# Attention of a pre-norm layer moved from elementwise products to 32x32 products on TensorE

## The chip, the cores and the metric

One Trainium2 chip, the same program on 8 cores, each with its own 512 tokens and all of the weights. A core has TensorE (PE), VectorE (DVE), ScalarE (ACT), GpSimd (POOL) and SyncE (SP), each working through its own instructions in order; semaphores tie them together. The metric is device microseconds of the slowest core, the median over runs.

## The reference, cut to what matters

`h`, `H` are heads of the same token `s`: the attention is over the 16 heads of one token, a 16x16 score matrix for each token, not over the sequence.

```python
x = x + _L0_attn_ref(_layernorm(x), W_qkv, W_out, b_out)
x = x + _L0_ffn_ref(_layernorm(x), gate_w, W1, W2, W3, Ws1, Ws2, Ws3)

qkv = (x @ W_qkv).reshape(b, s, 3, 16, 16)
scores = jnp.einsum('bshd,bsHd->bshH', q, k) / jnp.sqrt(jnp.float32(16))
w = jax.nn.softmax(scores, axis=-1)
attn = jnp.einsum('bshH,bsHd->bshd', w, v).reshape(b, s, 256)
return attn @ W_out + b_out
```

The second part is a mixture of experts: a router picks 4 of 16 experts (176 wide) from 2 of 4 groups, `g = silu(h1) * h3 * combine`, and a shared expert 352 wide is added without a weight. x is (4, 1024, 256); everything is float32.

## The kernel before, in words

**Tiles.** A core's 512 tokens are four tiles of 128, token on partition. Each tile goes through norm 1, queries/keys/values, attention, output projection and residual, norm 2, router, and the expert layer. The 3168 rows of the experts are packed into seven groups (five of 512, one of 384, one of 224), so there are 28 ticks k = 7t + group. A tick is `up(k, 0)` and `up(k, 1)` (h1 and h3), `silu(k)`, `gated(k)`, `g_transposed(k)`, `g_split(k)`, `g_rest(k)` and `down(k)`.

**Precision.** Every large product is three float32r products, hi x hi, hi x lo and lo x hi. Weights come in 43 pieces of at most 512 columns: ScalarE rounds a piece into `w_hi`, and the remainder `w_lo` is made on GpSimd (22 pieces of 512 columns), on VectorE (12) or on TensorE (9, `split_piece` at L1202, two float32 and one float32r product, copied out by ScalarE, `lo_out`, L295).

**Attention before.** Elementwise: `product` (L726 on VectorE, L560 on GpSimd) multiplies four heads by all sixteen, 1024 columns, and `reduced` (L746) sums over 16; eight of each for a tile, four for the scores and four for the output. Tile 0 has a form of its own (`first_product` L762, `first_reduced`, `first_joined`, and `first_summed` on TensorE, L1212). Between them `maximum`, `shift`, `softmax_exp`, `denominator`, `inverse_denominator` and `divide`.

**Ticks before.** For 16 ticks ScalarE weights the activations by `comb` (`weighted`, L345), so that VectorE has one product for `gated` (L880); in the others VectorE does it by spans of one expert (L883). For 16 ticks `g_rest` runs on GpSimd (L590), with a copy by ScalarE ahead of it (L356); otherwise on VectorE (L887).

**Order.** The order on each engine is written out by hand: the lists at the end of each engine's block. TensorE (L1222 to L1378) spreads the attention of tiles 1 to 3 over the ticks of the tile before. SP's queue (L274 to L280) has x of tile 0, three pieces of weights, x of tiles 1 to 3 (L277), then the other weights.

```python
for n, (lp, rp) in enumerate(((0, 0), (0, 1), (1, 0))):
    for k in range(KD):
        last = mm(to, left(lp, k), right(rp, k), start=(n == 0 and k == 0), stop=(n == 2 and k == KD - 1))
```

Of the kernel before, what the change touches and what calls it, by code (L numbers as in the profile page):

```python
# [19 lines left out]
F32 = mybir.dt.float32  # L20
# [13 lines left out]
BANK = 512  # L34

# [66 lines left out]
FIRST_REDUCED = 4  # L102


def on_pool(t, n):
    return n in ON_POOL.get(t, ())


def products(t, n, pool):

    done = [(u, m) for u in range(1, t + 1) for m in range(2 * PARTS) if (u, m) <= (t, n)]
    return sum(on_pool(u, m) == pool for u, m in done)


def reductions(t, n):

    return FIRST_REDUCED // 2 * (1 + n // PARTS) if t == 0 else FIRST_REDUCED + 2 * PARTS * (t - 1) + n + 1


def buffer_before(t, n):  # L120

    pool = on_pool(t, n)
    for u in range(1, t + 1):
        for m in range(2 * PARTS):
            if on_pool(u, m) == pool and products(u, m, pool) == products(t, n, pool) - 2:
                return reductions(u, m)
    return 0


def build(nc, x, weights, b_out, out):  # L130
    with ExitStack() as ctx:
# [3 lines left out]
        def ps(name):  # L135
            return ctx.enter_context(nc.psum_tensor(name, [P, BANK], F32))

        def sem(name):
            return ctx.enter_context(nc.semaphore(name))


# [5 lines left out]
        neg_ident = sb("neg_ident", [P, P], F32R)  # L147

# [3 lines left out]
        xn = [sb(f"xn{i}", [P, D]) for i in range(2)]  # L152
        nt = [sb(f"nt{i}", [P, 2, KD * P], F32R) for i in range(2)]
        xt = [sb(f"xt{i}", [P, 2, KD * P], F32R) for i in range(2)]
        qk = [sb(f"qk{t}", [P, 2 * D]) for t in range(TILES)]
        vt = [sb(f"vt{t}", [P, D]) for t in range(TILES)]
        prod = [sb(f"prod{i}", [P, PROD]) for i in range(2)]
        pool_prod = [sb(f"pool_prod{i}", [P, PROD]) for i in range(2)]
        score, att = sb("score", [P, D]), sb("att", [P, D])
        top, den, rden = sb("top", [P, HEADS]), sb("den", [P, HEADS]), sb("rden", [P, HEADS])  # L160
        stats, mv = sb("stats", [P, 2 * TILES, 6]), sb("mv", [P, 2 * TILES, 2])
        var, rstd = sb("var", [P, 2 * TILES]), sb("rstd", [P, 2 * TILES])
        neg_half = sb("neg_half", [P, 1])
# [3 lines left out]
        comb = [sb(f"comb{i}", [P, E]) for i in range(2)]  # L167
        hold = sb("hold", [P, 1])

        act_g = sb("act_g", [P, 4 * BANK])  # L170
        act_h = [act_g[:, i * BANK:(i + 1) * BANK] for i in range(2)]
        g = [act_g[:, (2 + i) * BANK:(3 + i) * BANK] for i in range(2)]

        wide_prod = act_g[:, :2 * PROD]
        gt = sb("gt", [P, BANK])
# [3 lines left out]
        assert 2 * BANK <= AT_WO  # L179

        h1, h3 = [ps(f"h1_{i}") for i in range(2)], [ps(f"h3_{i}") for i in range(2)]
        gps, y, pa, pb = ps("gps"), ps("y"), ps("pa"), ps("pb")

        consts, bias_in = sem("consts"), sem("bias_in")
        load_in = [sem(f"load_in{i}") for i in range(LOADS)]
        piece_hi, piece_ps = sem("piece_hi"), sem("piece_ps")
        piece_lo_v, piece_lo_p, piece_lo_a = sem("piece_lo_v"), sem("piece_lo_p"), sem("piece_lo_a")
        first_v, first_p, first_sum = sem("first_v"), sem("first_p"), sem("first_sum")
# [6 lines left out]
        prod_v, prod_p, red_done = sem("prod_v"), sem("prod_p"), sem("red_done")  # L195
        top_done, shifted, exp_done = sem("top_done"), sem("shifted"), sem("exp_done")
        den_done, rden_done, att_done = sem("den_done"), sem("rden_done"), sem("att_done")
# [5 lines left out]
        weighted_done, g_done = sem("weighted_done"), sem("g_done")  # L203
        gt_ps, gt_sb, ghi_done = sem("gt_ps"), sem("gt_sb"), sem("ghi_done")
        glo_v, glo_p = sem("glo_v"), sem("glo_p")
# [20 lines left out]
        def wait_split(eng, until):  # L226

            on_vector, on_tensor = (sum(k in of for k in range(until)) for of in (LO_ON_VECTOR, LO_ON_TENSOR))
            at_least(eng, piece_lo_v, on_vector)
            at_least(eng, piece_lo_a, on_tensor)  # L230
            at_least(eng, piece_lo_p, until - on_vector - on_tensor)

        def piece_bank(k):

            return (gps, y)[sum(j in LO_ON_TENSOR for j in range(k)) % 2]

        def first_part(n, eng):

            i = n % PARTS
            terms = slice(i * 4, (i + 1) * 4)  # L240
            if n < PARTS:
                left = qk[0][:, :D].rearrange("p (a s) -> p a s", s=HD)[:, :, None, terms]
                right = qk[0][:, D:].rearrange("p (b s) -> p b s", s=HD)[:, None, :, terms]
            else:
                left = score[:].rearrange("p (a s) -> p a s", s=HEADS)[:, :, None, terms]
                right = vt[0][:].rearrange("p (b s) -> p b s", s=HEADS)[:, None, :, terms]
            if i < 2:
                to = prod[i][:].rearrange("p (s a b) -> p a b s", s=4, a=HEADS)
            else:
                to = wide_prod.rearrange("p (a b s) -> p a b s", a=HEADS, b=HEADS)[:, :, :, (i - 2) * 4:(i - 1) * 4]  # L250
            shape = [P, HEADS, HEADS, 4]
            return eng.tensor_tensor(to, left.broadcast_to(shape), right.broadcast_to(shape), ALU.mult)

        def wait_products(eng, t, n):

            at_least(eng, first_v, 2 * PARTS - 2)
            at_least(eng, first_p, 2)
            at_least(eng, prod_v, products(t, n, False))
            at_least(eng, prod_p, products(t, n, True))

        def wait_g_lo(eng, ticks):

            on_pool_too = sum(k in GLO_ON_POOL for k in range(ticks))
            at_least(eng, glo_v, ticks - on_pool_too)
            at_least(eng, glo_p, on_pool_too)
# [4 lines left out]
        def _(sp):  # L270
# [16 lines left out]
        def _(act):  # L287
# [19 lines left out]
            def queries_keys_out(t):  # L307
                act.wait_ge(qk_ps, t + 1)
                copy(qk[t][:], h1[t % 2][:], ACT.Copy).then_inc(qk_sb, 1)
# [54 lines left out]
            def g_split(k):  # L364
# [3 lines left out]
                if k < 2:  # L368
                    act.wait_ge(v_ps, TILES)
# [1048 lines left out]
```

## Time and profile before

| | |
|---|---|
| median of 3 runs | 206.8 us (206.6 to 206.82) |
| profiled execution, slowest core (5) | span 210.5 us; no time beside the span is given for it |
| spans of all cores | 199.2 to 210.5 us |
| PE busy | 175.3 us (83%), 915 products and 915 weight loads |
| DVE busy | 155.8 us (74%), 276 |
| ACT busy | 98.8 us (47%), 211 |
| POOL busy | 110.2 us (52%), 79 |
| HBM read | 11.49 MB |

How to read it: the span goes from the first to the last instruction. Products are pipelined, so a busy PE is not a PE at its peak; what a product costs in a row of products is the distance from start to start. The granted clock is a share of TensorE's 2.4 GHz.

### The profile page before, as it was taken

The numbers are of one execution on the slowest core, as the hardware profiler recorded it, in microseconds if no ns is written. First come the engines' busy times: TensorE is split into PE (matmuls) and PEld (weight loads), VectorE is DVE, ScalarE is ACT, GpSimd is POOL, SyncE is SP. The second block draws the span as 40 slices with busy tenths as digits, with TensorE's granted clock in tenths as the row PEclk, the third lists the DMA queues.
The fourth block names the chain that finished last, engine by engine and source line by source line (L and its number), as shares of the span: only waits on it lengthen the run. The fifth ranks groups of instructions, "written<-read, shape, count | busy, mean of one in ns | idle before, by whom it ended". The sixth has DMA issues, their size and how long they took to land. (4 is left out here: it accounts for less than half of the span.)

```text
span 210.5 us, 2824 instructions; the slowest of 8 cores (199.2 to 210.5 us)
## 1 busy us (share of the span) xinstructions
PE 175.3 (83%) x915; PEld 149.5 (71%) x915; DVE 155.8 (74%) x276; ACT 98.8 (47%) x211; POOL 110.2 (52%) x79
## 2 busy tenths in 40 slices
PE   0384968488916999799789997997999999999995
PEld 0253657333805889798678897885899998889994
DVE  2299999999999899997987979999835335322341
ACT  4259168058725775545255374343352365125430
POOL 3469969966891488964952655394033210012200
PEclk9999999979985988888868888888888888888888
DMA  6999999700000000000000000000000000000000
GB/s 107 228 336 309 288 309 324 277 9 3 0 0 0 0 3 0 0 5 0 2 0 24 1 5 0 0 0 3 0 0 25 5 0 0 0 0 28 0 0 25
DMA packets 4781, 12.18 MB, mean 58 GB/s; under 512 B 640, under 2 KB 1920, under 8 KB 4768
## 3 DMA queue, kind: packets, MB, share of 16 engines
q1 hardware_dynamic: 4720, 11.88, 18.5%
q0 software_dynamic: 48, 0.13, 0.4%
q8 instruction: 7, 0.11, 0.2%
q14 instruction: 6, 0.05, 0.1%
HBM read 11.49 MB, written 0.52 MB: 57 GB/s over the span
## 5 line engine op out<-in xcount | busy, mean ns | idle before, releaser
L1093 PE MATMUL h<-w_hi,xt 128*128 128x512 f32 (+2 forms) x224 | 71.3, 419 | 9.3 <-DVE w_lo L677 5.9
L1093 PEld LDWEIGHTS h<-w_hi,xt 128*128 128x128 f32 x224 | 44.8, 221 | 15.4 <-DVE w_lo L677 6.3
L595 POOL TENSOR_TENSOR w_lo<-gt,w_hi 128x512 fp32r<-128x512 f32 (+2 forms) x16 | 20.0, 1252 | 48.0 <-ACT w_hi L371 48.0
L535 POOL TENSOR_TENSOR w_lo<-loaded,w_hi 128x512 fp32r<-128x512 f32 x22 | 36.0, 1660 | 7.6 <-ACT w_hi L293 7.6
L1093 PE MATMUL h<-w_lo,xt 128*128 128x512 f32 (+2 forms) x112 | 36.0, 407 | 0.0
L1198 PE MATMUL y<-w_hi 128*128 128x256 f32 (+1 forms) x100 | 31.9, 319 | 0.0
L1198 PE MATMUL y<-w_lo,w_hi 128*128 128x256 f32 (+1 forms) x100 | 30.6, 306 | 0.0
L1198 PE MATMUL y<-w_hi,w_lo 128*128 128x256 f32 (+1 forms) x100 | 30.5, 305 | 0.0
L293 ACT ACTIVATE w_hi<-loaded 128x512 fp32r<-128x512 f32 (+3 forms) x43 | 24.6, 616 | 8.8 <-DMA loaded<-weights 8.6
L1093 PEld LDWEIGHTS h<-w_lo,xt 128*128 128x128 f32 x112 | 23.7, 219 | 3.7
L371 ACT ACTIVATE w_hi<-gps 128x512 fp32r<-128x512 f32 (+2 forms) x28 | 15.4, 549 | 17.2 <-PE gps L1181 11.0
L883 DVE SCALAR_TENSOR_TENSOR act_g<-act_g,comb,h 128x176 f32<-128x176 f32 (+10 forms) x38 | 10.8, 340 | 16.4 <-PE gps L1181 12.2
L1198 PEld LDWEIGHTS y<-w_hi 128*128 128x128 f32 (+1 forms) x100 | 22.2, 222 | 0.5
L1198 PEld LDWEIGHTS y<-w_lo,w_hi 128*128 128x128 f32 (+1 forms) x100 | 22.2, 222 | 0.4
L343 ACT ACTIVATE act_g<-h 128x512 f32<-128x512 f32 (+2 forms) x28 | 15.0, 549 | 15.8 <-PE h L1093 11.1
L1198 PEld LDWEIGHTS y<-w_hi,w_lo 128*128 128x128 f32 (+1 forms) x100 | 22.2, 222 | 0.0
L353 ACT ACTIVATE act_g<-act_g,comb 128x176 f32<-128x176 f32 (+10 forms) x50 | 16.1, 398 | 10.6 <-DVE comb L867 10.5
L574 POOL TENSOR_TENSOR pool_prod<-score,vt 128x1024 f32<-128x1024 f32 x8 | 18.9, 2371 | 2.7 <-DVE att L759 1.4
L362 ACT ACTIVATE gt<-gps 128x512 f32<-128x512 f32 (+2 forms) x16 | 9.0, 563 | 23.2 <-PE gps L1181 21.7
L1181 PE MATMUL gps<-ident,act_g 128*128 128x128 f32 (+1 forms) x100 | 18.2, 308 | 0.3 <-DVE w_lo L891 0.3
L677 DVE TENSOR_TENSOR w_lo<-loaded,w_hi 128x512 fp32r<-128x512 f32 (+2 forms) x12 | 14.6, 1217 | 4.1 <-ACT w_hi L293 4.1
L574 POOL TENSOR_TENSOR pool_prod<-qk 128x1024 f32<-128x1024 f32 x7 | 17.1, 2448 | 0.0
(106 smaller groups left out, 288.6 us busy)
## 6 DMA issues: line engine op xcount, KB each, us to landing
loaded<-weights SPq DMA_DIRECT2D x18, 512.0 KB, 16.7
loaded<-weights SPq DMA_DIRECT2D x4, 256.0 KB, 6.7
out<-xs SPq DMA_DIRECT2D x4, 128.0 KB, 1.7
xs<-x SPq DMA_DIRECT2D x1, 384.0 KB, 8.5
loaded<-weights SPq DMA_DIRECT2D x1, 192.0 KB, 17.2
xs<-x SPq DMA_DIRECT2D x1, 128.0 KB, 2.7
bias<-b_out POOLq DMA_DIRECT2D x1, 128.0 KB, 6.7
loaded<-weights SPq DMA_DIRECT2D x1, 128.0 KB, 20.2
```

Source lines behind the costliest of these rows:

```text
L293: copy(w_hi[:, piece_cols(k)], unsplit(k), ACT.Copy).then_inc(piece_hi, 1)
L343: copy(act_h[k % 2][:, :n], h1[k % 2][:, :n], ACT.Silu).then_inc(silu_done, 1)
L353: last = copy(cols, cols, ACT.Copy, scale=comb[t % 2][:, e:e + 1])
L371: copy(g_hi[k % 2][:r, :n], gps[:r, :n], ACT.Copy).then_inc(ghi_done, 1)
L535: tt(w_lo[:, piece_cols(k)], unsplit(k), w_hi[:, piece_cols(k)].bitcast(F32), ALU.subtract).then_inc(piece_lo_p, 1)
L574: tt(pool_prod[index % 2].rearrange("p (g h d) -> p g h d", g=QUAD, h=HEADS), left.rearrange("p (h d) -> p h d", h=QUAD)[:, :, None, :].br ...
L595: tt(g_lo[k % 2][:r, :n], gt[:r, :n], g_hi[k % 2][:r, :n].bitcast(F32), ALU.subtract).then_inc(glo_p, 1)
L677: vec.tensor_tensor(w_lo[:, piece_cols(k)], unsplit(k), w_hi[:, piece_cols(k)].bitcast(F32), ALU.subtract).then_inc(piece_lo_v, 1)
L883: last = vec.scalar_tensor_tensor(g[k % 2][:, c0:c1], act_h[k % 2][:, c0:c1], comb[t % 2][:, e:e + 1], h3[k % 2][:, c0:c1], ALU.mult, ALU. ...
L1093: last = mm(to, left(lp, k), right(rp, k), start=(n == 0 and k == 0), stop=(n == 2 and k == KD - 1))
L1181: last = nc.tensor.transpose(gps[:r, j * P:(j + 1) * P], g[k % 2][:, j * r:(j + 1) * r], ident[:])
L1198: last = mm(y[:, :D], gp[k % 2][:r, rows], wp[:r, w], start=(grp == 0 and j == 0 and m == 0), stop=(grp == GROUPS - 1 and j == c - 1 and m ...
```

## The change

Every instruction of the elementwise attention goes, with its buffers, and with it the special form of tile 0. In its place q, k and v of a tile are copied (ScalarE) into rows of 32 columns for each head, 16 of them the head's, two a mask (for q and k) or a column of ones (for v), the rest zero. VectorE transposes blocks of 32x32, so that a partition quarter holds 32 tokens and the products of two tokens at once are 32x32x32. TensorE does 64 such float32 products (16 pairs by 4 quarters) in each of `dots`, `v_grouped` and `attended`, for each tile; successive ones lie in different quarters. The mask adds -1e30 between different tokens of a pair; the ones give the denominator.

```diff
+GROUP = 2
+PAD = GROUP * HEADS
+PAIRS = PAD // GROUP
-LO_ON_VECTOR = {1, 2, 5, 15, 18, 31, 32, 33, 34, 37, 39, 42}
-LO_ON_TENSOR = {3, 4, 10, 12, 20, 22, 23, 27, 28}
-GLO_ON_POOL = {4, 5, 6, 7, 8, 9, 10, 11, 13, 14, 15, 17, 18, 21, 22, 23}
-WEIGHTED_ON_SCALAR = {0, 1, 2, 3, 4, 6, 8, 9, 10, 11, 12, 14, 16, 21, 25, 27}
+LO_ON_VECTOR = {1, 3, 6, 12, 23, 25, 27, 28, 35, 37, 41, 42}
...
@@ sync
-            sp.dma_start(xs_all[:, D:].rearrange("p (t d) -> p t d", d=D),
-                         x_v[1:].rearrange("t p d -> p t d")).then_inc(x_in, 16)
@@ scalar
+            act.dma_start(xs_all[:, D:].rearrange("p (t d) -> p t d", d=D),
+                          x_v[1:].rearrange("t p d -> p t d")).then_inc(x_in, 16)
+                copy(qkv[:, :2, :, :HD], qps[:].rearrange("p (s h d) -> p s h d", s=2, d=HD), ACT.Copy).then_inc(qk_sb, 1)
+                copy(qkv[:, 2, :, :HD], vps[:, :D].rearrange("p (h d) -> p h d", d=HD), ACT.Copy).then_inc(v_sb, 1)
+                copy(vg[t % 2][:], vgps[:].rearrange("p (g d) -> p g d", d=PAD), ACT.Copy).then_inc(vg_sb, 1)
+                copy(scoret[:], scoret[:], ACT.Exp, scale=float(HD) ** -0.5).then_inc(exp_done, 1)
...
+            split_piece(38, 39, 40)
+            silu(0)
+            router_exp(0)
...
@@ gpsimd
+            split_piece(7, 8, 9, 10, 11, 13, 14, 15, 16, 17, 18, 19, 20, 21, 22)
+            inverse_deviation(1, 0)
...
@@ vector
+            def qk_transposed(t):
+                for s in range(2):
+                    vec.transpose(qkvt[:, s].rearrange("p t h -> p h t"), qkv[:, s]).then_inc(qkt_done, 1)
+            def v_transposed(t):
+                vec.transpose(qkvt[:, 2].rearrange("p t h -> p h t"), qkv[:, 2]).then_inc(vtt_done, 1)
+            def maximum(t):
+                vec.tensor_reduce(top[:], by_pair(dot[t % 2][:]), AX.X, ALU.max).then_inc(top_done, 1)
+            def shift(t):
+                vec.tensor_tensor(by_pair(score), by_pair(dot[t % 2][:]), top[:, :, None].broadcast_to([P, PAIRS, PAD]),
+                                  ALU.subtract).then_inc(shifted, 1)
+            def score_transposed(t):
+                vec.transpose(scoret[:], score[:]).then_inc(scoret_done, 1)
+            def divided(t):
+                vec.transpose(ao[:], ops[:].rearrange("p (t h) -> p h t", h=HEADS)).then_inc(ao_done, 1)
+                vec.reciprocal(rden[:, :, None], ao[:, :, HD:HD + 1]).then_inc(rden_done, 1)
+                vec.tensor_tensor(att[:].rearrange("p (h d) -> p h d", d=HD), ao[:, :, :HD],
+                                  rden[:, :, None].broadcast_to([P, HEADS, HD]), ALU.mult).then_inc(att_done, 1)
...
@@ tensor
+            def dots(t):
+                for g in range(PAIRS):
+                    for j in range(4):
+                        quarter, two, to = slice(PAD * j, PAD * j + PAD), slice(2 * g, 2 * g + 2), slice(PAD * g, PAD * g + PAD)
+                        last = mm(dot[t % 2][quarter, to], qkvt[quarter, 0, two, :], qkvt[quarter, 1, two, :], start=True, stop=True)
+            def v_grouped(t):
+                        last = mm(vgps[quarter, to], qkvt[quarter, 2, two, :], ident[quarter, quarter], start=True, stop=True)
+            def attended(t):
+                        last = mm(ops[quarter, to], vg[t % 2][quarter, g, :], scoret[quarter, to], start=True, stop=True)
...
```

TensorE's new order opens n1_transposed(0), queries_keys(0), n1_transposed(1), values(0), dots(0), queries_keys(1), n1_transposed(2), v_grouped(0), values(1), attended(0), queries_keys(2), dots(1), and goes on so: all of the four `dots` and `v_grouped` and `attended` of tiles 0 to 2 stand ahead of `up(0, 0)`, and `attended(3)` stands between `up(2, 1)` and `up(3, 0)`. The ticks then follow in a regular order, `up` some two to three ticks ahead of `down`. `weighted`, `lo_out`, the copies ahead of `g_rest` and TensorE's `split_piece` go: GpSimd makes the remainder of 31 pieces, VectorE of 12; VectorE does every `gated` by spans and every `g_rest`. On VectorE `routing(0, *range(15))` and `att_lo(1)` now stand ahead of `gated(0)`. `xt` and `comb` have a buffer for each tile, and the buffers of q, k, v and scores share memory with those of the ticks, so `silu(0)` waits for all transposes of q, k and v.

## Rows read from the trace of the kernel before

**Rows 1.** Cores: span and mean granted clock of two cores.
```profile
core 2: 203.8 us, clock 0.966
...
core 5: 210.5 us, clock 0.849
```
**Rows 2.** Windows of core 2: stretch, its length, busy us (instructions) by engine, granted clock.
```profile
8.00:54.00 46.00, 31.17 (x123) 20.93 (x123) 42.22 (x46) 24.21 (x51) 35.40 (x22) 1.00 0.70 233
...
66.00:75.00 9.00, 8.26 (x27) 6.66 (x28) 8.86 (x13) 6.11 (x15) 1.70 (x3) 0.65 0.00 0
...
112.00:146.00 34.00, 28.92 (x180) 25.27 (x179) 30.46 (x52) 16.50 (x37) 19.93 (x13) 0.98 0.01 5
146.00:201.20 55.20, 55.04 (x369) 50.38 (x369) 26.20 (x80) 23.58 (x49) 10.51 (x10) 1.00 0.02 6
```
**Rows 3.** Waits of core 2: us in total, times, longest.
```profile
PE pa L1104 <- DVE xn L709: 10.8, 4, 6.7
...
PEld h L1093 <- DVE w_lo L677: 10.0, 3, 6.3
```
**Rows 4.** Chain that ended last, core 2: start us, us, what.
```profile
149.20 0.44 PE gps L1181 x4
149.64 2.77 PE h L1093 x12
...
158.77 0.71 PE pb L1093 x6
...
164.08 0.22 PE pa L1104 x2
164.30 1.42 PE y L1198 x12
...
201.23 0.42 DVE xs L896
```
**Rows 5.** Timeline of core 2, weight loads of router and first `up`: start us, us.
```profile
54.80 0.30 PEld L1093 LDWEIGHTS pb<-w_hi,xt 128*128 128x128 f32 x2
55.03 0.30 PEld L1093 LDWEIGHTS h<-w_hi,xt 128*128 128x128 f32 x2
```
**Rows 6.** Timeline of core 2, `first_summed`, float32 products of 256 columns.
```profile
19.84 1.99 PE L1216 MATMUL pb<-prod,ident 128*128 128x256 f32 x8 [1.49 <-DVE prod L252]
```
**Rows 7.** Groups of VectorE, core 2, by form: count | busy us, mean ns.
```profile
L677 DVE TENSOR_TENSOR w_lo<-loaded,w_hi 128x512 fp32r<-128x512 f32 x10 | 11.8, 1178 | 3.8 <-ACT w_hi L293 3.8
L709 DVE TENSOR_SCALAR xn<-xs,mv,rstd 128x256 f32<-128x256 f32 x8 | 10.1, 1264 | 1.5 <-POOL rstd L541 1.4
L741 DVE TENSOR_TENSOR prod<-qk 128x1024 f32<-128x1024 f32 x5 | 9.7, 1934 | 0.0
L759 DVE TENSOR_REDUCE att<-pool_prod 128x64 f32<-128x1024 f32 x8 | 9.7, 1209 | 0.0
L880 DVE TENSOR_TENSOR act_g<-act_g,h 128x512 f32<-128x512 f32 x13 | 8.8, 678 | 6.3 <-ACT act_g L353 3.5 <-PE gps L1181 2.0 <-issue 0.8
...
L883 DVE SCALAR_TENSOR_TENSOR act_g<-act_g,comb,h 128x176 f32<-128x176 f32 x17 | 6.2, 391 | 0.0
L891 DVE TENSOR_TENSOR w_lo<-gps,w_hi 128x512 fp32r<-128x512 f32 x7 | 4.8, 686 | 4.7 <-ACT w_hi L371 4.7
...
L811 DVE TENSOR_TENSOR att<-att,rden 128x256 f32<-128x256 f32 x2 | 3.5, 1725 | 0.0
```
**Rows 8.** Groups of GpSimd, core 2, by form: the remainders of the weights.
```profile
L535 POOL TENSOR_TENSOR w_lo<-loaded,w_hi 128x512 fp32r<-128x512 f32 x22 | 36.0, 1659 | 7.3 <-ACT w_hi L293 7.3
```
**Rows 9.** Timeline of core 2, the head: statistics of tile 1, copy of q and k, piece 5.
```profile
13.14 0.43 DVE L685 BATCH_NORM_STATS2 stats<-xs 128x6 f32<-128x256 f32 x1 [1.06 <-DMA xs<-x]
...
14.48 0.58 ACT L309 ACTIVATE qk<-h 128x512 f32<-128x512 f32 x1
...
15.80 1.15 ACT L293 ACTIVATE w_hi<-loaded 128x512 fp32r<-128x512 f32 x2 [0.62 <-DMA loaded<-weights]
```

More of the change, by code:

```diff
@@ L226, in wait_split @@
         def wait_split(eng, until):
-            on_vector, on_tensor = (sum(k in of for k in range(until)) for of in (LO_ON_VECTOR, LO_ON_TENSOR))
+            on_vector = sum(k in LO_ON_VECTOR for k in range(until))
             at_least(eng, piece_lo_v, on_vector)
[L230 to L265, printed above, removed]
+            at_least(eng, piece_lo_p, until - on_vector)
         block = ctx.enter_context(nc.Block())
@@ L293, in split_piece @@
                     copy(w_hi[:, piece_cols(k)], unsplit(k), ACT.Copy).then_inc(piece_hi, 1)
-            def lo_out(k):
-                cols = piece_cols(k)
-                act.wait_ge(piece_ps, sum(j in LO_ON_TENSOR for j in range(k + 1)))
-                copy(w_lo[:, cols], piece_bank(k)[:, :cols.stop - cols.start], ACT.Copy).then_inc(piece_lo_a, 1)
             def n1_hi(t):
@@ L340, in silu @@
                 act.wait_ge(h1_ps, k + 1)
+                if k < 2:
+                    act.wait_ge(qkt_done, 2 * TILES)
+                    act.wait_ge(vtt_done, TILES)
                 at_least(act, g_done, k - 1)
                 copy(act_h[k % 2][:, :n], h1[k % 2][:, :n], ACT.Silu).then_inc(silu_done, 1)
[L345 to L362 removed]
             def g_split(k):
@@ L873, in gated @@
                 dve.wait_ge(silu_done, k + 1)
-                at_least(dve, weighted_done, sum(j in WEIGHTED_ON_SCALAR for j in range(k + 1)))
                 dve.wait_ge(h3_ps, k + 1)
                 at_least(dve, gt_ps, k - 1)
-                for e, c0, c1 in [(None, 0, n)] if k in WEIGHTED_ON_SCALAR else spans(grp):
+                for e, c0, c1 in spans(grp):
                     if e is None:
@@ L950, in _ @@
+            split_piece(25)
             n2_lo(0)
-            reduced(1, 3)
-            routing(0, 0)
-            maximum(1)
-            routing(0, 1, 2)
-            shift(1)
-            routing(0, 3, 4, 5, 6, 7, 8)
-            split_piece(15)
-            routing(0, 9, 10, 11, 12)
-            split_piece(18)
-            routing(0, 13, 14)
-            split_piece(31)
+            split_piece(27, 28)
+            routing(0, *range(15))
+            att_lo(1)
             gated(0)
-            product(1, 4)
@@ L985, in _ @@
-            gated(4)
             statistics(1, 1)
@@ L988, in _ @@
             variance(1, 1)
-            g_rest(3)
-            normalised(1, 1)
-            product(2, 2)
-            n2_lo(1)
-            gated(5)
-            reduced(2, 1)
-            reduced(2, 2)
-            gated(6)
-            routing(1, 0)
-            reduced(2, 3)
-            maximum(2)
-            routing(1, 1, 2)
-            split_piece(42)
-            routing(1, 3, 4, 5, 6, 7, 8, 9, 10, 11, 12, 13, 14)
+            g_rest(0)
+            gated(2)
+            split_piece(35)
+            normalised(1, 1)
+            split_piece(37)
+            n2_lo(1)
+            divided(3)
+            att_lo(2)
+            gated(3)
+            g_rest(1)
+            split_piece(41, 42)
+            gated(4)
+            g_rest(2)
+            gated(5)
+            g_rest(3)
+            routing(1, *range(15))
+            gated(6)
+            g_rest(4)
             gated(7)
-            reduced(2, 4)
+            g_rest(5)
             gated(8)
-            denominator(2)
-            product(2, 7)
+            g_rest(6)
             gated(9)
-            reduced(2, 5)
-            finish(0)
-            product(3, 0)
-            reduced(2, 6)
-            reduced(2, 7)
-            inverse_denominator(2)
-            gated(10)
-            divide(2)
-            reduced(3, 0)
-            att_lo(2)
-            product(3, 2)
+            g_rest(7)
             residual(2)
```

851 lines of the change are left out of this document (318 added, 533 removed).

## The prediction

> **What bounds the kernel now.** I read the cores first. Core 5 ends last, at 210.5 us, with a granted clock of 0.849; core 2 is the last of the undisturbed die, 203.8 us at 0.966 [rows 1]. The median of the runs, 206.8, lies between. Since all three runs agree within 0.2 us, I take them to have gone like core 2 and work against its 203.8, putting 3.0 us back at the end for what lies around it.
>
> Then the windows by stage [rows 2]. From 8 to 54 us VectorE is busy 42.2 of 46 and PE only 31.2: the first tile's attention and the split weights run on VectorE. From 112 to 146 VectorE still has 30.5 of 34, and PE has gaps. From 146 to 201.2 PE is busy 55.0 of 55.2 at full clock. So VectorE sets the pace for two thirds, PE for the last third. The waits name it: PE waits 10.8 us for xn and 10.0 for w_lo, both VectorE's [rows 3]. After such a pause the clock is at 0.65 for 9 us, which costs about 3 [rows 2].
>
> **What PE must still do from up(0, 0) on.** The chain at full clock gives prices from start to start [rows 4]: 12 products of 512 columns 2.77 us (0.231 each), 12 of `down` 1.42 (0.118), 4 transposes 0.44 (0.11), a projection 0.71, two transposes of x 0.22. A router's six take 0.66 by a load each 0.11 us [rows 5]. `up` costs for a tile 2 x 6 x (5 x 0.231 + 0.173 + 0.118) = 17.4 us (384 columns scaled, 224 as 256), four tiles 69.5. `down`: 4 x 25 x 3 x 0.118 = 35.4. Transposes of g: 100 x 0.11 = 11.0. Three projections, four routers, six pairs of transposes: 2.1 + 2.6 + 1.3 = 6.0. Together 122 us. Before, `up(0, 0)` starts at 55.1 [rows 5] and PE ends at 201.2 [rows 4], 146.1 us for these 122: 24 us are lost to pauses and to low clock. That loss is what the change can win, besides an earlier start.
>
> **What goes.** From VectorE: 9 products of 1.9 us, 24 reductions of 1.2 us [rows 7], 46 us together; tile 0's special form is a third of that again, and its steps are strided, and the small steps of four tiles come to some 2 us each: I take 30 for both, 75 of its 155. From GpSimd all products and all `g_rest`. From PE the 9 split pieces and 16 sums in the head, some 17 us, all while it had gaps.
>
> **What comes on VectorE.** Twenty block transposes of 512 elements. None is in the trace; the reduction gives 1.21 us for 1024, so 0.6 for 512, and I take that; not under 0.5, and as a product of this size beside a busy GpSimd (1.18, `w_lo`) at the top [rows 7]. Maxima 0.6 and shifts 0.69 (a PSUM read of 512, as L891). 16 more `g_rest` at 0.69 = 11 us, and 16 gates by spans: three of 0.39 in place of one of 0.68 is +0.5 each, 8 us [rows 7]. A tick then needs 1.2 + 0.7 = 1.9 us on VectorE against 2.77 + 1.42 + 0.44 = 4.6 on PE [rows 4, 7]: it no longer decides there. GpSimd makes 31 pieces at 1.66 = 51 us [rows 8], in the shade of 60 us before `up(4, 0)` needs the last of those that it uses; without that cover a piece late costs 1.3 to 1.7 us. On ScalarE less work remains than before.
>
> **x of tiles 1 to 3 first.** It lands ahead of the weights, so its 384 KB push the first weights back, by 1.6 us at the 233 GB/s of this stretch [rows 2]; SP's queue has one issue less, ScalarE's one more, ahead of its first piece. But tile 1's statistics had to wait only 1.1 us for it at 13.1 [rows 9]: a gain of one, a loss of one, taken as nothing. `queries_keys_out(0)` now stands behind piece 5 on ScalarE; that piece ends at 17.0 [rows 9], so the copy ends at 17.5 where it ended at 15.1.
>
> **The price of a small product.** 768 float32 products, each of them two weight loads and two products as the profile counts them (16 sums are 32 of each; eight take 1.99 us to the end of the last, which lasts some 0.4: 0.23 from start to start, two array cycles a column [rows 6]): 1536 pairs. On the full array a pair with a load of 128 columns and hardly any product costs 0.11 us [rows 5], so 32 columns cost 0.0275, and a product of 32 columns at 0.23 for 256 costs 0.029 and lies beside the load. One pair after another that is 28 ns. The quarters can share more: four fully side by side would be 7 ns. At the top is 110 ns, if a small load cost a full one. I take 14 ns, two at a time, because successive products touch neither each other's rows nor columns of the array, nearer to the router's row than to its quarter. X = 1536 x 0.014 = 21.5 us; ends 11 and 169.
> A row that bears on overlap: two loads 0.11 apart end 0.30 after the first began, so one lasts 0.19 and the next runs into it [rows 5]; on the full array the work is pipelined. The Trainium skill (TensorE: Matmul & The Clock Gate, Part 3) says more: products in different row groups start some 4 ns apart. By that figure X would be an estimated 6 us. The same page (Part 1) speaks against the change: start to start never falls under about 25 ns however few columns. By that X would be an estimated 38 us and the result an estimated 200, the lower half of rival 2. No row here has four quarters in use, so neither is seen.
>
> **The sum.** VectorE from 17.5 us to n2_lo(0): 18 transposes 0.62 = 11.2, four maxima and shifts 5.2, four pieces at 1.18 = 4.7, two `normalised` at 1.26 = 2.5, two divisions at 1.73 and reciprocals 3.9, small ones of about 0.42 (as L896 [rows 4]) 3.3, waits 2: 33, so 50.5. PE in the same stretch: from 18.8, q, k, v and the transposes 8.8 (three of 1.39, five of 0.71, five of 0.22 [rows 4]) and 11/12 of X = 19.7: 47.3. The two alternate along one chain, so I add 3: `up(0, 0)` at 54, as before. From there 122 + X/12 = 123.8. Losses: routing(0) and att_lo(1) stand before gated(0), so PE runs out after four `up` and waits some 3.5 us; 2 more for gates and rests of tile 0; one stretch of low clock 3 [rows 2]. Tail 2.6, as before from 201.2 to 203.8 [rows 1, 4]. 54 + 123.8 + 8.5 + 2.6 = 189, plus 3.0: **192 us**, 7% under 206.8.
>
> **The rivals.**
> 1. Forecast: small products at 8 to 20 ns a pair, VectorE sets the head, PE the rest. 181 to 199. Chance 0.52.
> 2. The small products go in single file or nearly, 22 to 33 ns a pair, X = 34 to 51. Then PE bounds the head: 18.8 + 8.8 + 1 + 0.92 X is 60 to 76, then 122 + X/12 + 6 + 2.6: 193 to 211, in the runs 196 to 214. For it: the router's row is just this [rows 5]; against: it had one full array. Chance 0.17, 0.07 of it faster, 0.09 slower. The point from which it decides: X = 45, 29 ns a pair.
> 3. **Slower**, one mechanism: load and product of a small pair take turns, because each must finish before the other may use its part, 28 + 29 ns, X = 88. Place: dots(0) to attended(2), all ahead of `up(0, 0)`. 18.8 + 8.8 + 81 = 109, + 122 + 7 + 6 + 2.6 = 247, in the runs 250. For it: no row shows small loads under small products. Chance 0.12.
> 4. VectorE stays the bound: transposes at 1.2 us and everything of tiles 1 and 2 (att_lo, divided, n2) wedged between the first gates. Head + 9, first ticks + 3: 204 at most, 196 to 204. For it: `normalised` took 1.26 us on average [rows 7], three times another step of 256 columns, 0.42 [rows 4]. Chance 0.10.
> 5. PE works through without a pause and the die falls to the 0.81 of core 5 more often: its last stage would take 1/0.81 x 0.9, some 13% more of 122, +14 to 16: 206 to 208. Against: core 2 held 1.00 for 55 us of unbroken products [rows 2]. Chance 0.06.
> 6. The early x does nothing: 1 us either way, inside all of these. And the change may not shorten PE's wait because the ticks' own loop (silu, gate, transpose, rest) is longer than a tick: about as before, 204 to 209. Chance 0.03.
>
> **How the numbers follow.** A measurement can tell 0.2% here, 0.4 us. Faster: 0.52 + 0.10 + 0.07 of rival 2 = 0.69. Slower: 0.12 + 0.09 of rival 2 + half of rival 5 and rival 6, 0.06 = 0.27. The same gets 0.04. The range goes from 181, where the quarters overlap fully and PE hardly waits, to 214, the upper end of rival 2; left out are rival 3 and a rest on either side. The forecast alone would span 181 to 199.
>
> **What would show it.** `dots` bursts of 64: at 14 ns a pair 1.8 us each, in rival 2 3.6, in rival 3 7. `up(0, 0)` at 54 rather than 67 or 109. VectorE dense until about 50 us and busy some 120 us in all. One PE pause of 3 to 4 us after the fourth `up`, then PE over 95% busy to the end. I am wrong if the head grows beyond 65 us, if block transposes take over 1 us, or if PE waits for VectorE after 90 us.

## The result, and the profile after

The changed kernel takes **211.3 us** (median of 4 runs, 211.06 to 211.64) against 206.7 for the kernel before beside it: ratio 1.0244, 95% interval 1.0211 to 1.0278. It is 2.4% slower. The forecast was 192 us and faster. 211.3 lies inside the range of 181 to 214, but on the other side of the kernel before.

Parts of the page of the slowest core (4): busy time, granted clock in 40 slices, and the queue that brings instructions (packets, MB, share). In the kernel before PE had 915 products and as many weight loads, and this queue brought 7 packets, 0.11 MB.

```profile
PE 169.2 (81%) x2392; PEld 147.2 (70%) x2392; DVE 109.9 (52%) x309; ACT 78.0 (37%) x141; POOL 50.0 (24%) x54
...
PEclk9999655557855558999999999999999999999999
...
q8 instruction: 19, 0.31, 0.6%
```

0.31 MB in 19 packets is 16 KB a packet. PE's 4784 instructions (products and weight loads) in 19 packets are some 252 each; the bursts below give 256. VectorE went from 155.8 us to 109.9 as planned. The clock, though, falls to half or between for most of slices 5 to 16, 21 to 84 us.

The cores, for the scale, and from here on core 5, whose pauses I could follow best: in it `up(0, 0)` starts at 69.4; on the eight cores it starts between 69.4 and 72.0.

```profile
core 4: 209.5 us, clock 0.878
core 5: 207.0 us, clock 0.901
```

The windows of core 5 that answer to [rows 2] (stretch, length, busy us and instructions of PE, PEld, DVE, ACT, POOL, granted clock, DMA share, GB/s):

```profile
8.00:54.00 46.00, 28.70 (x977) 23.56 (x978) 23.33 (x38) 21.63 (x44) 27.28 (x26) 0.74 0.74 226
66.00:75.00 9.00, 7.20 (x90) 5.87 (x81) 5.82 (x9) 7.02 (x13) 7.49 (x5) 0.50 0.01 4
112.00:146.00 34.00, 31.23 (x196) 27.49 (x196) 15.30 (x58) 10.62 (x18) 0.55 (x1) 1.00 0.02 5
146.00:201.20 55.20, 53.65 (x359) 48.56 (x358) 26.17 (x89) 16.66 (x30) 0.55 (x1) 1.00 0.02 6
```

From 8 to 54 us no engine is near full: VectorE has 23.3 of 46 where it had 42.2, PE 28.7, ScalarE 21.6, GpSimd 27.3. Something holds PE back that is not another engine's work. From 112 to 146 us PE is busy 92%, from 146 us on 97%, about the 95% of the forecast. The waits of core 5 (us in total, times, longest) say what it is:

```profile
PE ops L868 <- issue: 8.0, 3, 5.2
PE vgps L857 <- issue: 7.6, 3, 3.2
...
PE dot L846 <- issue: 3.9, 2, 2.8
...
PE dot L802 <- DVE xt L509: 1.8, 1, 1.8
```

"issue" is a wait for nothing that the profile shows. There are eight of them, 19.5 us, all inside the bursts of small products. Before, PE's longest waits were for xn and w_lo [rows 3]. The timeline of PE on core 5 shows where they lie (start, us, what, count, and in brackets the idle time ahead):

```profile
22.99 0.74 PE L857 MATMUL vgps<-ident,work 32*32 32x32 f32 x63 [2.13 <-issue]
...
24.57 0.70 PE L868 MATMUL ops<-work,vg 32*32 32x32 f32 x58
30.47 1.17 PE L868 MATMUL ops<-work,vg 32*32 32x32 f32 x70 [5.20 <-issue]
31.57 1.22 PE L802 MATMUL qps<-w_hi,nt 128*128 128x512 f32 x2
32.59 1.05 PE L802 MATMUL qps<-w_lo,nt 128*128 128x512 f32 x2
33.45 1.05 PE L802 MATMUL qps<-w_hi,nt 128*128 128x512 f32 x2
34.43 0.96 PE L846 MATMUL dot<-work 32*32 32x32 f32 x52
38.18 1.28 PE L846 MATMUL dot<-work 32*32 32x32 f32 x76 [2.79 <-issue]
...
44.08 1.29 PE L857 MATMUL vgps<-ident,work 32*32 32x32 f32 x79 [3.17 <-issue]
...
51.09 1.29 PE L857 MATMUL vgps<-ident,work 32*32 32x32 f32 x128
...
58.34 1.13 PE L846 MATMUL dot<-work 32*32 32x32 f32 x110 [1.10 <-issue]
59.32 0.34 PE L857 MATMUL vgps<-ident,work 32*32 32x32 f32 x18
61.91 1.66 PE L857 MATMUL vgps<-ident,work 32*32 32x32 f32 x107 [2.25 <-issue]
...
69.38 1.22 PE L802 MATMUL dot<-w_hi,xt 128*128 128x512 f32 x2 [1.80 <-DVE xt L509]
```

Read it by counting. From the start at 30.47 to the next pause there are 70 + 6 + 52 = 128 products; from 58.34 to the next, 110 + 18 = 128. With their weight loads that is 256 instructions, one packet. A burst isn't cut where data are late, but wherever a packet ends. The distances from restart to restart are 7.5, 7.7 and 5.9 us while the weights load (22.99, 30.47, 38.18, 44.08), and 3.6 at 58.34 to 61.91, when the DMA engines are quiet. So where packets bound it PE gets a pair every 28 ns, and every 46 to 60 ns while weights load, though the burst at 51.09, at full clock, ran 128 pairs in 1.29 us, 10 ns each.

The transfers of this queue can be placed in time too. The lines are, in turn: core 5 from 8 to 69.4 us, core 5 from 28.1 to 29.1 us, and the kernel before, core 2, from 8 to 54 us (packets, MB, share of 16 engines).

```profile
q8 instruction: 11, 0.18, 1.1%
...
q8 instruction: 1, 0.02, 5.8%
...
q8 instruction: 1, 0.02, 0.2%
```

Eleven packets come ahead of `up(0, 0)`, where the kernel before had one by 54 us. On core 5 four of them start to move at 20.7, 28.2, 35.8 and 41.7 us, and PE starts again at 22.99, 30.47, 38.18 and 44.08. All eight restarts lie 1.3 to 1.5 us behind the landing of a packet. The transfer itself is short even beside the weights, some 0.9 us (5.8% of 16 engines for 1 us); what grows there is the time before it starts.

The small products by form on core 5 (x512 are four bursts of 128; count, busy us, mean ns, idle ahead of them):

```profile
L846 PE MATMUL dot<-work 32*32 32x32 f32 x512 | 7.7, 226 | 6.0 <-issue 3.9 <-DVE work L519 2.1
L857 PE MATMUL vgps<-ident,work 32*32 32x32 f32 x512 | 7.0, 214 | 7.6 <-issue 7.6
L868 PE MATMUL ops<-work,vg 32*32 32x32 f32 x512 | 6.8, 210 | 8.0 <-issue 8.0
```

And VectorE by form, to set beside [rows 7]: the block transposes of q and k, of v, of the scores and of the results, and the rests and gates of the ticks.

```profile
L636 DVE TENSOR_TENSOR w_lo<-qps,w_hi 128x512 fp32r<-128x512 f32 x20 | 13.7, 685 | 9.4 <-ACT w_hi L292 9.3
L519 DVE STREAM_TRANSPOSE work<-work 128x512 f32<-128x512 f32 x8 | 7.7, 1036 | 7.7 <-PE dot L846 5.8 <-ACT work L243 1.9
L628 DVE SCALAR_TENSOR_TENSOR work<-work,comb,vgps 128x176 f32<-128x176 f32 x20 | 7.2, 391 | 0.0
...
L527 DVE STREAM_TRANSPOSE work<-work 128x512 f32<-128x512 f32 x4 | 4.2, 1050 | 6.9 <-ACT work L251 6.9
L546 DVE STREAM_TRANSPOSE work<-work 128x512 f32<-128x512 f32 x4 | 2.8, 709 | 1.1 <-PE ops L868 1.0
L551 DVE STREAM_TRANSPOSE ao<-ops 128x512 f32<-128x512 f32 x4 | 2.8, 708 | 5.5 <-PE ops L868 5.5
```

### The profile page after: what moved, and what is told of

It is laid out like the page before. It is cut to its first block, busy times and chain, and to the rows that moved or that the text cites. A ratio compares the mean times of both kernels' runs of the same rounds, so it can differ in the third digit from the quotient of the medians.

```text
span 209.5 us, 5588 instructions; the slowest of 8 cores (206.8 to 209.5 us)
## 1 busy us (share of the span) xinstructions
PE 169.2 (81%) x2392; PEld 147.2 (70%) x2392; DVE 109.9 (52%) x309; ACT 78.0 (37%) x141; POOL 50.0 (24%) x54
## 4 chain that ended last, share of the span: by engine, by line
PE 69%; issue 12%; DVE 9%; DMA 5%; ACT 2%; SPq 1%; DVEq 0%; ACTq 0%
PE ops L938 15%; PE dot L802 14%; PE vps L802 10%; PE vgps L802 7%; PE qps L920 5%; DMA loaded<-weights 5%; PE dot L846 4%; PE vgps L857 3%; PE qps L802 3%; PE pb L802 3%; DVE work L628 3%; PE ops L868 3%; DVE w_lo L459 2%; SPq L210 1%; PE pa L813 1%
## 5 line engine op out<-in xcount | busy, mean ns | idle before, releaser
L407 POOL TENSOR_TENSOR w_lo<-loaded,w_hi 128x512 fp32r<-128x512 f32 (+2 forms) x31 | 40.0, 1316 | 16.0 <-ACT w_hi L229 16.0
L802 PE MATMUL dot<-w_hi,xt 128*128 128x512 f32 (+2 forms) x112 | 35.2, 396 | 2.1 <-DVE xt L509 2.1
L938 PE MATMUL ops<-w_hi 128*128 128x256 f32 (+1 forms) x100 | 28.7, 287 | 0.0
L938 PE MATMUL ops<-w_lo,w_hi 128*128 128x256 f32 (+1 forms) x100 | 28.1, 281 | 0.0
L938 PE MATMUL ops<-w_hi,w_lo 128*128 128x256 f32 (+1 forms) x100 | 28.0, 280 | 0.0
L802 PEld LDWEIGHTS dot<-w_hi,xt 128*128 128x128 f32 x112 | 19.7, 199 | 4.5 <-DVE xt L509 2.5
L938 PEld LDWEIGHTS ops<-w_hi 128*128 128x128 f32 (+1 forms) x100 | 18.8, 188 | 0.7
L938 PEld LDWEIGHTS ops<-w_lo,w_hi 128*128 128x128 f32 (+1 forms) x100 | 18.8, 188 | 0.6
L802 PE MATMUL vps<-w_hi,xt 128*128 128x512 f32 (+2 forms) x56 | 17.9, 402 | 1.2 <-DVE work L628 1.2
L938 PEld LDWEIGHTS ops<-w_hi,w_lo 128*128 128x128 f32 (+1 forms) x100 | 18.8, 188 | 0.0
## 6 DMA issues: line engine op xcount, KB each, us to landing
loaded<-weights SPq DMA_DIRECT2D x1, 128.0 KB, 19.7
```

Source lines behind the costliest of these rows:

```text
L407: tt(w_lo[:, piece_cols(k)], unsplit(k), w_hi[:, piece_cols(k)].bitcast(F32), ALU.subtract).then_inc(piece_lo_p, 1)
L938: last = mm(y[:, :D], gp[k % 2][:r, rows], wp[:r, w], start=(grp == 0 and j == 0 and m == 0), stop=(grp == GROUPS - 1 and j == c - 1 and m ...
```

## The experiments

My theory from here on: the head is bounded by how fast TensorE gets its instructions, and that supply is slower while the weights load. Three rivals: only the arrays' time of the products counts; the early x delays the weights; the low clock alone is to blame. Each edit is against the changed kernel where nothing else is said, and each ratio is to the kernel before, which took 206.0 to 206.6 us beside these runs and 206.7 beside the changed kernel. So a difference of 0.7 us or less between two of these kernels isn't safe.

**x back on SP's queue** (`x_on_sp`).

```diff
@@ sync
                 load(k)
+            sp.dma_start(xs_all[:, D:].rearrange("p (t d) -> p t d", d=D),
+                         x_v[1:].rearrange("t p d -> p t d")).then_inc(x_in, 16)
@@ scalar
-            act.dma_start(xs_all[:, D:].rearrange("p (t d) -> p t d", d=D),
-                          x_v[1:].rearrange("t p d -> p t d")).then_inc(x_in, 16)
```

> Only the request for x of tiles 1 to 3 goes back to SP's queue, behind three weights. Theory 1 (TensorE's instructions arrive too slowly for the small products): up(0, 0) stays at about 69 us and the time at 211, within 1 us. Theory 2 (the early x pushes the first weights back and so lengthens the head): 1.5 to 3 us faster, 208 to 210.

213.1 us, ratio 1.0358 [1.0296, 1.0421]; `up(0, 0)` on core 5 at 71.1 where it was 69.4. Neither theory had it: the first allowed 1 us, the second expected a gain. The early x is worth some 2 us (1.8 by the times, 2.3 by the ratios), and it isn't the cause of the loss.

**The loads paced** (`paced2`). Load k waits until load k-2 has landed, so that fewer transfers queue at a time.

```diff
             for k in range(PIECES_QKV, LOADS):
+                if k >= PIECES_QKV + 2:
+                    sp.wait_ge(load_in[k - 2], 16)
                 load(k)
```

> SP asks for a load of weights only when the one two before it has landed, so that the DMA queues are never deep. Theory 1, with the further claim that fetches of instructions stand behind the queued weights: fetches of TensorE's instructions come 3.5 to 4.5 us apart in the stretch from 20 to 45 us in place of 7.5, the three pauses of 5.2, 3.2 and 2.8 us inside bursts shrink to 1 to 2, up(0, 0) at 61 to 65, the time 203 to 207. Theory 3 (the pauses come from something in the small products themselves, such as a change of the array's layout): pauses unchanged, time 211 or, by later weights, more.

209.9 us, ratio 1.0210 [1.0166, 1.0254]. I had expected 203 to 207. On core 5 the packets of instructions do start closer together while weights load, 4.0 to 5.7 us apart between 24 and 43 us in place of 6.0 to 7.6, and the waits called issue fall from 19.5 to 16.0 us. But PE's waits for the transposes of q and k grow from 2.1 to 4.5 us and those for w_lo from 2.7 to 4.1, and `up(0, 0)` comes at 71.4 on this core (68.2 in the median of the cores, where it was 70.7). At the end 1.4 us arrive, 0.7 by the ratios, whose intervals overlap: a gain clear of noise isn't shown.

**Every small product twice** (`doubled`), with the same operands.

```diff
                         last = mm(dot[t % 2][quarter, to], qkvt[quarter, 0, two, :], qkvt[quarter, 1, two, :], start=True, stop=True)
+                        last = mm(dot[t % 2][quarter, to], qkvt[quarter, 0, two, :], qkvt[quarter, 1, two, :], start=True, stop=True)
...
```

> Every small product is issued twice, the output is the same. By the products' own time (1.3 to 2 us for 64) it costs 12 x 1.5 = 18 us at most. By theory 1 it costs twelve more fetches, 3.5 us each where the DMA is quiet and 7.5 where it is not: 42 to 60 us, and up(0, 0) at 107 to 120. A single file of 28 ns a pair, as in rival 2, would give +43 too, but then a burst without a pause would last 3.6 us for 128 pairs and not 1.3.

258.1 us in one run, 46.8 more, and `up(0, 0)` on core 5 at 110.7, both inside what the supply had forecast. The second products add 12 packets (31 in all), so each costs 3.9 us. On core 5 the span grows by 46.0: PE is busy for 27.7 us more, above the 21.5 of as many products by the groups above (the granted clock fell from 0.90 to 0.84), and the waits called issue grow by 18.0, from 19.5 to 37.5. The arrays' time alone doesn't give the 46.8. The packets do: on core 5 they start 3.4 to 4.3 us apart from 41 to 108 us, one after another.

**v regrouped on VectorE** (`v_on_vector`). `v_grouped`'s 64 products a tile, and ScalarE's copy behind them, give way to one more block transpose. The result is the same.

```diff
@@ scalar, four times
-            values_grouped(0)
...
@@ vector
+                dve.wait_ge(vtt_done, t + 1)
+                at_least(dve, o_ps, t - 1)
+                vec.transpose(vg[t % 2][:].rearrange("p g d -> p (g d)"), qkvt[:, 2].rearrange("p t h -> p (t h)")).then_inc(vg_sb, 1)
@@ tensor, four times
-            v_grouped(0)
...
```

> v_grouped, which is a transposition of 32x32 blocks by an identity, is done by a block transpose on VectorE (0.7 to 1.05 us a tile), so 256 of the 768 small float32 products go, 1024 instructions, and ScalarE's copy behind them. Theory 1: four fetches fewer in the head, some 4 x 3.5 to 7.5 us less waiting: up(0, 0) at 52 to 58, time 195 to 202. If only the products' own time counts (64 took 1.3 us): 5 us of PE go, 206. If VectorE bounds the head: 4 us are added to it and the time stays above 205.

199.1 us (198.55 to 199.63), ratio 0.9686 [0.9639, 0.9733]: 12.2 us less than the changed kernel, and 3% faster than the kernel before. Its page has 15 packets in place of 19, and core 5 has 7 ahead of `up(0, 0)` (8 to 57.8 us) in place of 11. That line, and the waits of core 5:

```profile
q8 instruction: 7, 0.11, 0.9%
...
PE dot L845 <- issue: 7.8, 3, 3.9
...
PE ops L867 <- issue: 1.6, 2, 1.2
```

The waits called issue fall by 10.1 us, to 9.4, and `up(0, 0)` starts at 57.8, 11.6 earlier. All four of these bursts lay ahead of it; they were 7.0 us of busy time. The gain lies between that and four packets at 3.6, 14.4 us, and nearer to these; ScalarE's copy, gone too, and two of PE's waits for VectorE that are new here (2.3 us each) are in it.

**Paced on top of it** (`v_paced3`; as above, but load k waits for load k-3).

> v_on_vector with SP's loads paced, each waiting for the one three before it. If fetches wait behind deep queues, the two pauses of 3.9 and 2.5 us in dots(1) and dots(2) shrink and 1 to 3 us are won against v_on_vector: 196 to 198. If the later weights cost more than the fetches give back, as the small gain of paced2 (211.3 to 209.9) allows: 199 to 201.

198.5 us, ratio 0.9626 [0.9582, 0.9671]: 0.6 us better, between the two expectations, and the intervals overlap. The median of `up(0, 0)` over the cores moves from 57.9 to 56.6.

**Full products among the small ones** (`v_warm`). On `v_on_vector`, between 16 small pairs each, one full product whose result nobody reads, 42 in tiles 0 to 2.

```diff
+                    if t < 3 and g % 2 and g < PAIRS - 1:
+                        mm(vgps[:], w_hi[:, :P], w_hi[:, :BANK], start=True, stop=True)
```

> v_on_vector with seven unused 128x128x512 products (0.23 us each at full clock, 14 instructions in all) strewn into each burst of small ones of tiles 0 to 2, 42 of them, 9.7 us of products whose results nobody reads. Theory A (TensorE waits for instructions, and the low clock follows from these pauses): the added products lie in the pauses, up(0, 0) stays within 2 us of 57.8, the clock is at half speed for less than the 34 us of v_on_vector, and the time is 195 to 200. Theory B (TensorE's own work bounds the head): 8 to 10 us more, 207 to 209.

215.9 us, ratio 1.0476 [1.0407, 1.0546], 17 us worse, more than either theory allowed; `up(0, 0)` on core 5 at 74.2. The timeline of core 5 at full clock, with the weight load of one full product:

```profile
29.77 0.33 PE L869 MATMUL ops<-work,vg 32*32 32x32 f32 x16
30.02 0.19 PEld L871 LDWEIGHTS vgps<-w_hi 128*128 128x128 f32 x1
30.02 0.49 PE L871 MATMUL vgps<-w_hi 128*128 128x512 f32 x1
30.45 0.33 PE L869 MATMUL ops<-work,vg 32*32 32x32 f32 x16
```

From one group to the next it takes 0.68 us. Sixteen pairs at 10 ns and a product of 512 columns at 0.23 [rows 4] would be 0.39. So each way from small to full products and back costs some 0.3 us more, 42 times. The full product's weight load, 0.19 us, starts no earlier here than the product's own record, so part of the 0.3 may be a load that isn't hidden; how much is the change alone isn't shown. The Trainium skill (TensorEngine Tiling (Array Packing), Key Properties) says that changing the tiling mode drains the engine; the 0.3 us agree with that. The stretch between two packets was filled by this: the waits called issue fell to 0.5 us. But it gained nothing, and the clock still fell to half in several stretches. So this run doesn't say what a steady clock alone would be worth.

**Sixteen products in the same quarter before the next** (`v_one_quarter`). On `v_on_vector`, the two loops of all bursts are swapped; same products, other order.

```diff
-                for g in range(PAIRS):
-                    for j in range(4):
+                for j in range(4):
+                    for g in range(PAIRS):
```

> v_on_vector with the two loops of dots and attended changed round, so that 16 small products follow one another in the same partition quarter before the next quarter comes. Instructions are the same in number. If the 10 ns a pair come from quarters side by side, as the prediction held: an unbroken burst of 128 pairs takes 3.6 us (28 ns a pair) in place of 1.3 to 2, hidden in part by the fetches, the time 200 to 212. If the price is one of issue and not of place in the array: 1.3 to 2 us again, the time 198 to 200.

222.3 us in one run, above the 200 to 212 expected. A burst of core 5 at nearly full clock (granted 0.92), and the windows of 32.3 us in the head and of one later burst:

```profile
52.59 4.19 PE L867 MATMUL ops<-work,vg 32*32 32x32 f32 x128
...
32.40:64.70 32.30, 32.06 (x548) 29.30 (x546) 14.29 (x22) 13.92 (x28) 6.75 (x6) 0.61 0.32 103
...
58.30:64.70 6.40, 6.40 (x129) 6.33 (x128) 1.35 (x3) 3.74 (x7) 0.00 (x0) 0.50 0.00 0
```

4.2 us for 128 pairs is 33 ns a pair, against 10 with the quarters in turn. It is single file, as rival 2 of the prediction had it, and it doesn't happen in the changed kernel. No burst of this run waits for issue: it now lasts longer than the 3.6 us of a packet. And yet the clock is low: PE is busy 32.06 of 32.30 us at a granted 0.61, and all of the 6.40 us at 0.50. So the low clock doesn't need the pauses.

**attended(2) behind `up(0, 0)` and the router** (`v_late`). On `v_on_vector`, a burst fewer ahead of `up(0, 0)`; the transpose of tile 3's scores and its exponential go later too.

```diff
@@ tensor
             dots(3)
-            attended(2)
             n2_transposed(0)
...
             router(0)
+            attended(2)
```

> v_on_vector with attended(2) moved from ahead of n2_transposed(0) to behind up(0, 0) and the router, and the transpose and exponential of tile 3 after it. The 256 instructions are then fetched while products of 512 columns run. Instruction theory: up(0, 0) starts 2.5 to 4 us earlier and most of it stays, 195.5 to 198. If the products' time or VectorE sets the head: the burst only changes place, 198.5 to 200.

200.0 us, ratio 0.9692 [0.9641, 0.9743]: nothing gained, where the supply theory had forecast 195.5 to 198; 200 is its rival's figure. `up(0, 0)` starts at 58.9 on core 5. The wait moved:

```profile
PE pa L812 <- DVE xm L492: 7.6, 2, 6.7
```

PE stood 6.7 us for tile 0's second norm. VectorE did `divided(1)` and a split piece ahead of it, and on PE tile 0's transpose and projection had stood behind other tiles' products. So tile 0's chain had become the bound; taking one burst away from it gave VectorE's order the word.

**Tile 0 first everywhere** (`v_first`). `v_paced3`, with tile 0's transpose and projection ahead of `dots(2)` and `attended(1)`, `attended(2)` behind the router, and tile 0's steps ahead of other tiles' and of split pieces on VectorE and ScalarE.

```diff
@@ tensor
             values(2)
+            att_transposed(0)
             dots(2)
+            projection(0)
             queries_keys(3)
-            att_transposed(0)
             values(3)
             attended(1)
-            projection(0)
             dots(3)
-            attended(2)
             n2_transposed(0)
...
             router(0)
+            attended(2)
```

> v_paced3 with tile 0 put first in the orders: att_transposed(0) and projection(0) ahead of the bursts dots(2), attended(1) and dots(3) of the other tiles, attended(2) behind the router, normalised(1, 0) and n2_lo(0) on VectorE ahead of divided(1) and two split pieces, silu(0) ahead of six split pieces on ScalarE. Theory (the head is a chain of tile 0 that stands behind bursts, each of which costs a fetch and not its products): att_transposed(0) moves from 43 us to 36 or so, up(0, 0) from 57 to 48 to 52, the time to 190 to 195. Rival: what bounds the head is the number of fetches ahead of up(0, 0), which falls by only one: up(0, 0) at 54 to 56, 196 to 198.

**194.25 us** (6 runs, 193.81 to 195.27), ratio 0.9456 [0.9405, 0.9507]. It beats both kernels. On core 5 `up(0, 0)` starts at 51.6 instead of 57.2 in `v_paced3`; over the cores the median goes from 56.6 to 50:

```profile
51.61 1.22 PE L804 MATMUL dot<-w_hi,xt 128*128 128x512 f32 x2 [3.24 <-DVE xt L508]
```

**One burst twice, in the head (`twice_head`) or among the ticks (`twice_ticks`).** On `v_on_vector`, the 128 pairs of `dots(1)` or those of `attended(3)` a second time.

```diff
-                for g in range(PAIRS):
+                for g in [g for _ in range(2 if t == 1 else 1) for g in range(PAIRS)]:
```

> v_on_vector (199.1 us) with the 128 small products of dots(1), which lie in the head, issued a second time with the same operands; the results are the same. The burst of 128 pairs costs 1.3 to 2.0 us of arrays' time by the bursts of after. Theory 1 (in the head TensorE waits for its instructions, which arrive in packets of 256): one more packet falls into the head, where packets lie 4 to 7.5 us apart, so the head grows by 3.5 to 7.5 us, 202.5 to 206.5 us in all, and the waits called issue grow by more than 2 us. Theory 2 (only the arrays' time counts): 1.3 to 2 us more, 200.4 to 201.1 us.

203.8 us, 4.7 more; `up(0, 0)` moves by 6.0, from 57.8 to 63.8, and the waits called issue grow from 9.4 to 12.0 us. The doubled burst is all three lines, 52 + 128 + 76 = 256 pairs:

```profile
27.80 0.96 PE L845 MATMUL dot<-work 32*32 32x32 f32 x52
31.85 1.93 PE L845 MATMUL dot<-work 32*32 32x32 f32 x128 [3.10 <-issue]
38.60 1.28 PE L845 MATMUL dot<-work 32*32 32x32 f32 x76 [4.81 <-issue]
```

> v_on_vector (199.1 us) with the 128 small products of attended(3) issued a second time; they lie behind up(0,0), between large products. The packet of instructions that they add is fetched while large products of 1.4 us a pair run. Theory 1 (the supply of instructions costs only where TensorE has nothing long to do): 1.3 to 2 us more, 200.4 to 201.1 us, and no wait called issue of over 0.5 us there. Rival (a packet costs its 3.6 us wherever it lies): 202.7 us or more.

203.5 us, 4.4 more, where I expected 1.3 to 2: the cover that I had named, large products ahead of the burst, did not hold.

```profile
72.85 1.97 PE L867 MATMUL ops<-work,vg 32*32 32x32 f32 x211
77.02 0.71 PE L867 MATMUL ops<-work,vg 32*32 32x32 f32 x45 [2.21 <-issue]
77.66 1.22 PE L801 MATMUL dot<-w_hi,xt 128*128 128x512 f32 x2
```

211 pairs, 422 instructions, pass, then PE waits 2.2 us, and the next large products run at half clock (1.22 us for two, where 0.74 is usual at this place). So one burst behind large products has its instructions at hand and two in a row have not. A burst of 1.3, a wait of 2.2 and about a microsecond of low clock make the 4.4. The rival, a packet at its 3.6 us wherever it lies, had forecast 202.7 or more and was right in size; but the plain `attended(3)` in the changed kernel ran its 128 pairs between large products in 1.3 us with no wait, so a packet costs nothing there until a second one follows at once.

**The orders of `v_first` alone** (`order_only`), with v's products still on TensorE and no pacing.

> The changed kernel (211.3 us) with v's products still on TensorE and no pacing of the loads, but with the orders of v_first: tile 0's transpose and projection ahead of dots(2), attended(1) and dots(3), attended(2) behind the router, and tile 0's steps first on VectorE and ScalarE. v_first gained 4.2 us over v_paced3 by these orders. Theory (the end is set by tile 0's chain as far as up(0,0), and every burst ahead of it on TensorE delays it by its instructions): up(0,0) 4 to 7 us earlier than the 69.4 of after, 204 to 208 us. Rival (the number of instructions ahead of the last token's work decides, in whatever order they come): up(0,0) may start earlier, but the pauses come behind it instead, 210 to 212 us.

210.8 us, ratio 1.0199 [1.0138, 1.0260]; the rival's 210 to 212, and not clear of the changed kernel's 1.0244. On core 5 `up(0, 0)` starts at 65.2, 4.2 earlier, but PE then meets the burst that stood ahead of it, and waits 2.2 us for xm besides, where it had waited 0.3 (start, us, what, idle time ahead):

```profile
65.22 1.22 PE L803 MATMUL dot<-w_hi,xt 128*128 128x512 f32 x2 [0.93 <-DVE xt L510]
...
84.02 0.44 PE L814 MATMUL pa<-ident,xm 128*128 128x128 f32 x2 [2.24 <-DVE xm L497]
```

I had expected 204 to 208. Over the cores `up(0, 0)` comes 4 us earlier in the median (66.7 for 70.7), the spans end 1.1 earlier (207.0 for 208.1). The same orders were worth 4.2 us where four bursts fewer stood in the head. So they paid where v's bursts were gone (there with the loads paced), and little or nothing where they stood. That the supply of instructions sets the head in the second case, so that orders mostly move its price about, is the reading that fits; no run tests it by itself.

## Why the prediction was wrong

**What failed is one step: PE's share of the head, "11/12 of X = 19.7".** It took the arrays' time of the small products for the time in which PE can do them, and put the supply of instructions at nothing. The mean price did come out: 7.7 + 7.0 + 6.8 = 21.5 us busy for 1536 pairs, 14.0 ns each, which is the X of the forecast. That is luck in part: at full clock a pair took 10 ns, so that X would be 15, and the low clock, which the forecast didn't have in the head, brought it back. What was missing is that each pair is also two instructions to be fetched. PE's head on core 5: it enters the stretch at 17.5 (18.8 in the forecast), is busy for 30.7 us up to `up(0, 0)` (8.8 + 19.7 = 28.5), and idle for 21.2: the 19.5 called issue and the 1.8 for xt are all of it. The small products are 18.5 of the 30.7, without `dots(0)`, which was done by then; the large ones and transposes are 12.2 where 8.8 stood, at a granted clock of 0.70. 17.5 + 30.7 + 21.2 = 69.4, in place of 54.

**Behind `up(0, 0)` the sum held.** From there to the end core 5 took 137.6 us, the forecast 134.9. PE was idle for 5.1 of them up to 202 us (5.5). The pause of 3.5 us after the fourth `up` didn't come; the longest waits up to 110 us were 0.3. In its place the low clock took more than the 3 us: at 0.50 from 69.4 to 75 and 0.89 to 85, some 2.8 + 1.1 = 3.9. The rest that lay around the span was 1.8 against 3.0.

The difference for the slowest core is then 71.4 - 54 = 17.4 in the head, 138.1 - 134.9 = 3.2 behind it, and -1.2 around it: 192 + 19.4 = 211.4, as measured but for rounding.

**The steps one by one.**
- VectorE relieved: right. 109.9 us busy against "some 120"; it doesn't bound the head (28.1 of the 51.9 us from 17.5 to 69.4) nor the ticks, and `g_rest` and the gates cost 0.69 and 0.39 as taken.
- Block transposes: too cheap. 12 of 20 took 1.04 us, 8 took 0.71, where 0.62 stood in the sum; one of the signs that I had set for being wrong. VectorE had the room, so this is little of the loss.
- The early x "taken as nothing": it is a gain of some 2 us.
- Low clock as a rival "against: core 2 held 1.00": core 5 held 1.00 from 85 to 180 us again. But it was at 0.50 from 30 to 42, 0.67 from 42 to 54 and 0.75 from 54 to 66; the forecast had no low clock in the head. (By its own terms, 1/0.81 x 0.9, the "13%" of this rival is 11%.)
- The rivals: 211.3 is inside rival 2's 196 to 214, but its mechanism isn't there: single file was measured at 33 ns and needs another order of the products. Rival 3, load and product in turns, is out at 10 ns a pair. No rival had the supply of instructions.
- The price by a page, 38 us for X: the Trainium skill (TensorE: Matmul & The Clock Gate, Part 1) puts the floor between two starts at about 25 ns. The trace doesn't agree: 128 products and 128 weight loads in 1.29 us are 10 ns from product to product. The other estimate, 6 us for X, wasn't reached either: at 10 ns X is 15.

**What stays open.** How much of the head is the low clock by itself: `v_one_quarter` shows that it comes without the pauses too, but no run has the small products in turn, their instructions at hand and a full clock. Why packets come at 5.9 to 7.7 us while the weights load and at 3.6 otherwise: the transfer isn't longer, its start is later, and the pacing shows that the loads bear on it, not through what. And how many packets PE holds ahead: 422 instructions passed unbroken in `twice_ticks`, more than one packet, which only bounds it.

## What to carry to other kernels

Cost many small instructions twice, by the engine's time and by their supply, and take the larger: here 256 of TensorE's instructions for each 3.6 us, up to 7.7 beside a full load of weights. A sign of it in a profile is a wait called issue that cuts bursts at equal counts of instructions, and a packet count of the instruction queue that nearly triples. Where such a burst can be one instruction on an engine with room, as the block transpose for `v_grouped`, that is worth more than its busy time; and better orders paid here only once that was done.

## What the runs showed of the hardware

- Small float32 products of 32x32x32 with their loads: 10 ns a pair with the four quarters in turn at full clock (1.29 us for 128), 33 ns with 16 in a row in the same quarter (4.2 us at a granted 0.92; 50 ns at 0.50).
- Instructions come to TensorE in packets of 16 KB, 256 instructions. Where it waited for them it went on every 3.6 us with quiet DMA engines and every 5.9 to 7.7 us with up to 311 GB/s of other traffic, 1.3 to 1.5 us after a packet had landed; the transfer beside the weights took some 0.9 us.
- TensorE can be busy without a pause and still be granted the low clock: 0.61 over 32 us of `v_one_quarter`, busy for 32.06 of 32.30.
- A change from small to full products and back costs some 0.3 us at full clock; a weight load of 0.19 us that isn't hidden may be part of it.
- A block transpose of 128x512 float32 took 1.04 us where its result went to a strided view (q, k and v), and 0.71 where the result was dense: the scores, and the results of the attention, read by a stride from PSUM.
